# Idle full-height products beside the row and key scores of the first batch and the last key scores of layer 0's last batch

## The diff under test

`keep_busy` multiplies the identity by the row mask into a bank whose content nobody reads before it is written again. Each call issues two products with 128 rows and 512 columns in bf16. They follow each of the 24 row fills and the first six key pairs of the first batch (bank `MISC`), and the key pairs 5 to 11 of layer 0's last batch (bank `HB`, behind a wait for the last expert's read of that bank). No other engine's program changes.

```diff
+            def keep_busy(o, n):
+                for _ in range(n):
+                    pe.matmul(o[:], m["ident_bf"][:], m["row_mask"][:].unsqueeze(1).broadcast_to([P, 4, P]),
+                              start=True, stop=True)
+
...
                         ins.then_inc(s["row_scores"], 1)
+                        if blocks == 0:
+                            keep_busy(MISC, 2)
                         yield
...
                         ins.then_inc(s["key_scores"], 1)
+                        if blocks == 0 and q < HALF:
+                            if q == 0:
+                                pe.wait_ge(s["max_rows"], 1 + 2)
+                            keep_busy(MISC, 2)
+                        if last and q >= HALF - 1:
+                            pe.wait_ge(s["lin_in"], 1 + BLOCKS)
+                            keep_busy(HB, 2)
                         yield
```

## What the kernel has to compute

```python
x = L0_attn_x                        # (8, 256, 256)
xn = _layernorm(x)
s = _L0_attn_ref(xn, ...)            # 32 heads of 8, 8 key groups, rope, causal softmax
g = _silu(_L0_ffn_ref(xn, ...))      # 16 experts, the best 4 of each token
x = x + s * g
xn = _layernorm(x)
s = _L1_attn_ref(xn, ...)            # 16 heads of 16, causal softmax
g = _silu(_L1_ffn_ref(xn, ...))      # gated, 704 hidden, quantised weights
x = x + s * g

# inside _L0_attn_ref
scores = jnp.einsum('bhqd,bhkd->bhqk', q, k)
scores = jnp.where(causal, -jnp.inf, scores)
attn = jax.nn.softmax(scores / jnp.sqrt(jnp.float32(HD)), axis=-1)
ctx = jnp.einsum('bhqk,bhkd->bhqd', attn, v)
```

## Baseline

| what | value |
|---|---|
| median of three runs | 1119.91 us (1113.23 to 1120.07) |
| the profiled execution, its time and its span | 1123.84 us, 1122.1 us |
| mean granted TensorE clock | 0.944 |
| TensorE matmuls busy | 985.4 us (88%) |
| VectorE busy | 667.6 us (59%) |
| ScalarE busy | 430.4 us (38%) |
| GpSimd busy | 301.9 us (27%) |

### One profiled run, no edit

The page is one execution under the profiler, slowest core; times in us unless marked ns, Lnnn a source line. Parts: engine busy times, 40 slices in busy tenths (PEclk is TensorE's granted clock), DMA queues, the critical chain, the costliest instruction groups (busy, mean ns, idle before and its releaser), DMA issues. The chain is left out here.

```text
span 1122.1 us, 18502 instructions
## 1 busy us (share of the span) xinstructions
PE 985.4 (88%) x5215; PEld 609.8 (54%) x5216; DVE 667.6 (59%) x1675; ACT 430.4 (38%) x856; POOL 301.9 (27%) x547
## 2 busy tenths in 40 slices
PE   1976798898898898898998997699999999999997
PEld 0732454554554554554554553376776667667665
DVE  7476472572572572583572583576867667686772
ACT  2325225335325325326325333134443343443333
POOL 5014225225125224225225215312211211222000
PEclk9775899998998998999999997699999999999999
DMA  8621011110110111111111115101101110110000
GB/s 284 242 106 47 28 45 40 42 49 28 47 44 33 47 43 33 44 46 34 47 44 33 47 35 182 49 20 43 34 28 34 33 34 24 42 34 28 20 10 11
DMA packets 36653, 59.16 MB, mean 53 GB/s; under 512 B 7080, under 2 KB 30592, under 8 KB 36112
## 3 DMA queue, kind: packets, MB, share of 16 engines
q1 hardware_dynamic: 27840, 26.17, 7.1%
q0 software_dynamic: 6864, 18.75, 6.0%
q10 hardware_dynamic: 1920, 13.89, 3.2%
HBM read 41.26 MB, written 16.91 MB: 52 GB/s over the span
## 5 line engine op out<-in xcount | busy, mean ns | idle before, releaser
L811 PE MATMUL bank<-large,expert_work 128*128 x316 | 153.5, 609 | 0.0
L1322 DVE TENSOR_SCALAR expert_work<-bank 128x256 f32<-128x256 f32 x79 | 33.5, 424 | 173.0 <-PE bank L811 173.0
L1277 DVE TENSOR_REDUCE nmax<-ring 128x2 f32<-128x512 f32 (+1 forms) x192 | 119.7, 681 | 2.0 <-PE ring L700 1.2
L937 ACT ACTIVATE shared<-ring 128x1024 f32<-128x1024 f32 x96 | 95.8, 1024 | 62.6 <-PE ring L759 30.0
L973 ACT ACTIVATE expert_work<-expert_work 128x256 f32<-128x256 f32 x79 | 33.0, 417 | 173.0 <-DVE expert_work L1322 173.0
L1670 PE MATMUL bank<-xnT,large 128*128 128x256 f32 (+1 forms) x384 | 92.9, 381 | 0.0
L831 PE MATMUL bank<-w,expert_work 128*128 x316 | 87.2, 400 | 0.0
L441 POOL DMA_INDIRECT rows_in<-normed_rows,rows_no x79 | 82.7, 1046 | 15.6 <-issue 8.6
L811 PEld LDWEIGHTS bank<-large,expert_work 128*128 128x128 f32 x316 | 59.0, 195 | 45.0 <-issue 39.5
L437 POOL COPY rows_no<-block_tokens 128x1 uint32 (+1 forms) x79 | 15.5, 196 | 248.1 <-PE bank L637 235.2
L521 POOL TENSOR_SCALAR_AFFINE_SELECT shared<-shared 128x512 f32<-128x512 f32 (+1 forms) x90 | 77.7, 879 | 0.0
(11 more groups left out here) (267 smaller groups left out, 2083.4 us busy)
## 6 DMA issues: line engine op xcount, KB each, us to landing
expert_rows<-expert_work SPq DMA_DIRECT2D x77, 128.0 KB, 1.8
large<-in_w ACTq DMA_DIRECT2D x2, 4096.0 KB, 20.2
w<-in_w ACTq DMA_DIRECT2D x2, 2048.0 KB, 10.1
attention_rows<-s_sb SPq DMA_DIRECT2D x9, 256.0 KB, 2.1
large<-attention_rows SPq DMA_DIRECT2D x9, 256.0 KB, 2.7
normed_rows<-w SPq DMA_DIRECT2D x8, 256.0 KB, 18.2
out_x<-dout SPq DMA_DIRECT2D x8, 256.0 KB, 2.2
shift<-nmaxT SPq DMA_DIRECT2D x96, 6.0 KB
```

Source lines behind the costliest of these rows:

```text
L811: ins = pe.matmul(HB[:], rowsT[:, c * P:(c + 1) * P], w1[:, c, bass.ds(e * 2 * I, 2 * I)], start=False, stop=(c == KC - 1))
L937: act.activation(dst, PAIR[slot].rearrange("p (g n) -> p g n", g=2), ACT.Exp, scale=float(HD0) ** -0.5).then_inc(s["probs"], 1)
L1277: V.tensor_reduce(dst, src, AX.X, ALU.max, negate=True).then_inc(s["row_max"], 1)
L1322: V.tensor_scalar(gate, HB[:, 0:I], LIMIT, 0.5, ALU.min, ALU.mult).then_inc(s["gate_in"], 1)
```

## Expected

VectorE paces the row scores until the added products make TensorE the limit. First batch +6.5 us (6.5 + 2 - 2), last batch about 0, sum given as +6 us, less 1 us: 1125 us, range 1115 to 1134 us.

## Timing with the edit

New time over old: 1.0069, so slower.

| | before | after |
|---|---|---|
| median of 20 runs | 1114.59 us (1107.33 to 1120.07) | 1128.69 us (1113.82 to 1136.09) |
| profiled execution, time and span | 1123.84 us, 1122.1 us | 1130.34 us, 1128.6 us |
| mean granted TensorE clock | 0.944 | 0.952 |

The ratio is 1.0069 with a 95% interval of 1.0041 to 1.0097, about 8 us more. That ratio leaves out the four longest runs of the changed kernel; the means over all 20 runs are 1125.5 and 1115.2 us, 10 us apart. The three runs behind the median of 1119.91 us are among the 20 of before; two of them are among the three longest. The times of the changed kernel lie in two groups: nine from 1113.82 to 1124.11 us, eleven from 1128.53 to 1136.09 us.

What follows compares the result with a forecast made beforehand.

Steps and rivals of the forecast that it cites:

- The term for the row scores: First batch's row fills: two added products make a fill about 0.87 us against VectorE's 0.60 us, costing 6.5 us.
- The clock fell in the wait behind the row scores: First batch, wait for the turned maxima and their transfer: the new products end before it, so the clock still falls.
- The term for the first key scores: First batch's first six key fills: 12 products, 5.1 us at half clock, about half in waits for ScalarE: +2 us.
- The 2 us given back by cheaper context products: First batch's first context products: cheaper if the clock rises earlier than before, -2 us.
- The extra 1 us taken off for an earlier turn of the clock: First batch: the clock's turn coming earlier than counted takes 1 us off the sum.
- The step that was expected to be open: Layer 0's last batch, last seven key scores: 0.6 chance of 3 us saved, 0.4 of 5 us added, about 0.
- strongest way to the other side: Key scores of both batches: full-height products hold the clock, saving more than 6.5 us, for 1114 us.

## Looking back

### Why the prediction was right, and which terms of it were off

The forecast was 1125 us: slower by 5 us than the 1119.91 us that three runs of the kernel before had given. Measured were 1128.69 us (median of 20) and a ratio of 1.0069 (1.0041 to 1.0097). The direction held and the size held roughly: about 8 us by the ratio and 10 us by the means, where 5 us were forecast. That 1125 and 1128.69 us lie so close is in part luck: the median of three that it started from lies 5 us above the median of 20 (1114.59 us), and the medians are 14 us apart because more than half of the changed kernel's runs lie in the upper of two groups.

**The main cause: the added products of the first batch occupy TensorE where it sets the pace.** The change adds products of full height (128 rows) to TensorE that nobody reads, so that its clock stays up: behind the row scores and six pairs of key scores of the first batch, and behind seven pairs of the last. In three traces with the whole change the first batch takes 83.6 to 84.0 us from its first row maximum to batch 1, against 75.3 us before: over 8 us. With the 48 products of the row scores alone the kernel was slower by a factor of 1.0056 (1.0028 to 1.0085); with the 12 of the key scores alone by 1.0036 (1.0000 to 1.0072); with the 14 of the last batch alone it was unchanged, 1.0000 (0.9971 to 1.0029). In the traces the row products alone make the first batch 4.1 us longer (79.4 us) and the key products alone 3.5 us (78.8 us).

**The term for the row scores was 6.5 us; it is 5.8 us, and its mechanism is shown.** The prediction had VectorE's 0.60 us for a maximum as the pace, 0.16 us of slack for TensorE in each fill, and two products of 0.21 us, which makes a fill 0.87 us. Maxima now come every 0.82 us instead of 0.60, and the stage grew from 16.2 to 22.0 us. With the same number of products at a quarter of the width TensorE stayed under VectorE's pace, the 22 maxima took 13.28 us as against 13.25, and the time did not change (1.0015, 0.9983 to 1.0047).

**The clock fell in the wait behind the row scores, as the prediction expected.** In the three traces of the whole change the key scores of the first batch begin at a granted clock of 0.50. With the row products alone the clock outlived that wait and fell about one microsecond into the key scores.

**The term for the first key scores was 2 us; it is 3.8 us where it matters.** The prediction took half of the products' time to lie in waits for ScalarE. The first four key pairs have nearly no such waits (0.26 us before), and the routing's counting products, whose counts VectorE needs to place the tokens, stand right behind them: 11.7 us after the maxima are cast instead of 7.9 us. Up to the first context product 2.8 us of this are left (18.2 and 15.4 us after the cast).

**The 2 us given back by cheaper context products did not come back in time.** With the key products alone, the context products ran at full clock, a group of eight in about 0.87 us instead of 1.71 us, and TensorE then waited 3.61 us for an exponential which stood behind the routing on ScalarE. With the whole change the clock fell again after the first group (0.88 us, the next 1.65 us), and TensorE still waited 1.92 us for that exponential. What holds that stage up is the routing's chain through VectorE, started by the delayed counting products; before, the same exponential waited 0.73 us for the context products, so that cheaper ones could give back about that much and not 2 us. The extra 1 us taken off for an earlier turn of the clock was named without a row. The counting products did run faster, 1.8 us instead of 2.4 us. In all, of the 9.6 us that the row and key terms come to in the trace (5.8 and 3.8), 1.3 us came back by the end of the batch, where the prediction gave back 3 us of its 8.5 us.

**The step that was expected to be open was open.** For the last batch the prediction gave 6 chances in 10 to the clock being held and 3 us saved, and 4 in 10 to 5 us lost, a mean near nothing. It read the clock as down throughout this stage from one stretch of 2 us at 0.50; in the trace of the kernel before it stood at 1.00 from 689 to 692 us, before it fell, so that the question was whether it falls again and not whether it rises. Both outcomes occur, in executions of one and the same kernel: 34.7 us from key pair 6 (of 12, counted from 0) to layer 1 with the clock at 1.00, 43.8 us with it at 0.50, against 39.7 to 41.3 us in four traces without the added products. With the last batch's products alone and the clock held it was 35.5 us. So a held clock saves 4 to 7 us and a fallen one costs 2.5 to 4 us. Traced executions near 1130 us (two) had the long form and one at 1117.68 us the short one; that all eleven runs between 1128 and 1136 us are such, which would make it 9 chances in 20 instead of 6 in 10, is argued from these three and not shown. The prediction's strongest way to the other side, that the products hold the clock in the key scores of both batches, came about in the last batch of some executions and in the first batch in no trace of the whole change.

**Why the clock holds in one execution and not in another is open.** In both outcomes the same products run after the same wait; in the two executions where it held (the last batch's products alone, and the whole change in the faster execution) the clock had come up 2.5 and 3.3 us before key pair 7, and in the two where it fell 2.1 and 1.9 us before; four executions do not make a rule. The Trainium skill, "TensorE: Matmul & The Clock Gate", section What's actually happening, says that the place where the clock turns varies from run to run of one kernel; these traces agree, with the rise 3.3 us before key pair 7 in one execution of the whole change and 1.9 us before it in another. No run tried other amounts of work there.

**The profiled pair looks milder than the sum of its parts, by chance of the middle batches.** The trace after has 8.3 us more in the first batch and 4.1 us more from key pair 6 on, and is only 6.5 us longer. The middle batches, unchanged by the edit, took 543.8 us before with four falls of the clock and 537.6 us after with two; the other stretches add 0.3 us.

### What to carry to other kernels

Filler work for the clock is only free up to the slack of the engine that feeds it: work out the pace of the stage (here 0.60 us for a maximum) and TensorE's share of it (0.44 us) first, and keep the filler below the rest. Put it where TensorE waits and not where others wait for it, and look at what stands behind it in program order, here the routing's counting products. A faster clock in a stage pays only if TensorE's chain ends that stage; and where one trace shows the clock held, take another of the same kernel before believing it.

### What the runs showed of the hardware

- Key scores on 32 rows, with masks and two added full-height products of 512 columns behind each pair, kept TensorE busy for 10.00 of 10.00 us at a granted clock of 0.50 (696 to 706 us of the profiled execution). In another execution of the same kernel the same mix was busy for 10.00 of 10.00 us at 1.00 (690 to 700 us).
- In the middle batches the clock costs time by how long it is withheld and not by how often it falls. Take one minus the granted clock over stretches of 2 us, summed from the first product of batch 1 to the first key product of the last batch, without the low stretch that all executions begin with:

| executions | falls | clock withheld | stretch |
|---|---|---|---|
| whole change, the faster one | 1 | 1.7 us | 534.3 us |
| whole change as profiled; row products; narrow row products; last batch's products | 2 each | 5.0 to 5.1 us | 537.0 to 537.6 us |
| first key scores' products | 3, all short | 5.1 us | 537.6 us |
| whole change, the slower one | 3 | 8.5 us | 540.7 us |
| before | 4 | 11.9 us | 543.8 us |

This alone spreads the times of kernels with the same middle batches by some 10 us.
